# Two transformer layers in one pipeline: the preparation, the first and the last blocks rebuilt, the loop written out

**Profile.** One profiled execution on the slowest core, in us unless ns is written; L12 is line 12 of the kernel. 1 busy time (PEld: TensorE's weight loads), 2 busy tenths in 40 slices (PEclk: granted clock), 3 DMA queues, 4 the chain that ended last, 5 costly groups with the idle time before them and its releaser, 6 DMA issues.

```text
span 1102.7 us, 23080 instructions
## 1 busy us (share of the span) xinstructions
PE 935.9 (85%) x8080; PEld 679.5 (62%) x8080; DVE 784.7 (71%) x3968; ACT 472.2 (43%) x789; POOL 208.0 (19%) x159
## 2 busy tenths in 40 slices
PE   4986816899899989899999988998999897967975
PEld 4764515578567765577568755786667654744753
DVE  5154696699759975799579964997699757874212
ACT  0133413472646255553565263635563555314312
POOL 0010312230114030411041220401041302110110
PEclk8689857999999999899999998999999999989898
DMA  8360000100010012000010102100100110000000
GB/s 307 130 240 21 10 1 2 40 30 2 2 53 1 1 50 84 21 11 1 15 41 1 49 2 84 30 1 2 40 15 1 50 44 1 1 1 20 1 1 20
DMA packets 29475, 39.36 MB, mean 36 GB/s; under 512 B 4512, under 2 KB 25120, under 8 KB 28848
## 3 DMA queue, kind: packets, MB, share of 16 engines
q1 hardware_dynamic: 29360, 37.85, 10.3%
HBM read 28.34 MB, written 9.50 MB: 34 GB/s over the span
## 4 chain that ended last, share of the span: by engine, by line
PE 50%; DVE 32%; issue 8%; ACT 6%; DMA 2%; SPq 1%; POOL 1%; DVEq 0%; ACTq 0%; POOLq 0%
PE bank L1180 48%; DVE left L1047 9%; DVE top L1045 8%; DVE negm L1011 4%; DVE xh L891 3%; DVE negm L1076 2%; PE bank L1253 2%; DVE arena L1069 2%; ACT arena L778 2%; ACT arena L804 1%; DMA qk<-in_rows 1%; DVE x L973 1%; DVE arena L1038 1%; DVE vpad L1002 1%; DMA out<-x 1%
## 5 line engine op out<-in xcount | busy, mean ns | idle before, releaser
L1180 PE MATMUL bank<-w_m,arena 128*128 128x256 f32 x512 | 114.7, 385 | 2.4 <-issue 2.4
L595 POOL TENSOR_SCALAR veps<-mv 128x4 f32<-128x4 f32 (+1 forms) x33 | 7.9, 240 | 561.7 <-DVE mv L886 561.7
L1180 PEld LDWEIGHTS bank<-w_m,arena 128*128 128x128 f32 x512 | 98.2, 193 | 17.5 <-issue 3.7
L635 POOL TENSOR_TENSOR eS<-arena,top 128x1024 f32<-128x1024 f32 x32 | 61.9, 1934 | 223.5 <-DVE top L1045 223.5
L1047 DVE MATCH_REPLACE8 left<-top,arena 128x64 f32<-128x64 f32 x512 | 100.0, 215 | 0.0
L1047 DVE MATCH_REPLACE8 left<-top,left 128x64 f32<-128x64 f32 x512 | 100.0, 214 | 0.0
L759 ACT ACTIVATE arena<-bank 128x512 f32<-128x512 f32 x128 | 66.1, 603 | 69.3 <-PE bank L1180 69.3
L794 ACT ACTIVATE rden<-bank,chan 128x512 f32<-128x512 f32 x64 | 44.0, 688 | 103.1 <-PE bank L1180 82.4
L1180 PE MATMUL bank<-qr,w_m 128*128 128x512 f32 x256 | 83.3, 406 | 1.3 <-ACT qr L719 1.1
L1011 DVE TENSOR_REDUCE negm<-bank 128x4 f32<-128x512 f32 x128 | 78.7, 688 | 6.6 <-PE bank L1180 6.6
L1180 PE MATMUL bank<-qr,m_low 128*128 128x512 f32 x256 | 80.9, 398 | 0.0
(11 more groups left out here) (116 smaller groups left out, 1905.5 us busy)
## 6 DMA issues: line engine op xcount, KB each, us to landing
w_m<-in_w_m SPq DMA_DIRECT2D x4, 1024.0 KB, 5.2
kbd<-keys_by_head SPq DMA_DIRECT2D x8, 512.0 KB, 3.4
arena<-in_w_ada SPq DMA_DIRECT2D x1, 2304.0 KB
xin<-in_x SPq DMA_DIRECT2D x4, 512.0 KB, 4.1
arena<-in_w_m SPq DMA_DIRECT2D x1, 2048.0 KB, 10.3
out<-x SPq DMA_DIRECT2D x4, 512.0 KB, 2.9
gate<-gate_rows SPq DMA_DIRECT2D x12, 128.0 KB, 3.5
gated_bias<-gate_rows SPq DMA_DIRECT2D x12, 128.0 KB, 3.7
```

The costliest lines, as they stand in the source:

```text
L635: nc.gpsimd.tensor_tensor(eS[:], S[:, t, :].rearrange("p (h n) -> p h n", h=H), top[:, :, 0:1].to_broadcast([P, H, LC]), ALU.subtract).the ...
L1180: return nc.tensor.matmul(dst, lhsT, rhs, start=start, stop=stop)
```

**Timings so far.**

| stretch, us | what runs | PE busy, us | DVE busy, us | granted TensorE clock | GB/s |
|---|---|---|---|---|---|
| 0 to 25 | preparation | 10.24 | 15.66 | 0.91 | 303 |
| 25 to 50 | preparation | 22.55 | 3.80 | 0.57 | 111 |
| 50 to 75 | block 0's front begins | 21.35 | 13.97 | 0.91 | 303 |
| 125 to 150 | block 1's front, block 0's top-k | 11.00 | 22.82 | 0.80 | 11 |
| 672 to 790 | one full step | 109.55 | 93.54 | 0.97 | 21 |
| 983 to 1102.7 | drain, last part | 89.69 | 39.97 | 0.90 | 9 |

**Reference program.**

```python
m = silu(cond) @ w_ada + b_ada                       # 9 x 256 a sequence
sh_msa, sc_msa, g_msa, sh_mca, sc_mca, g_mca, sh_mlp, sc_mlp, g_mlp = split(m)
h = ln(x) * (1 + sc_msa) + sh_msa
x = x + g_msa * self_attn(h)     # rolled by 64 tokens, softmax in windows of 128
h = ln(x) * (1 + sc_mca) + sh_mca
x = x + g_mca * topk_cross(h, ctx)    # 64 keys, only the 16 best of each query and head
h = ln(x) * (1 + sc_mlp) + sh_mlp
x = x + g_mlp * ((silu(h @ w_m1a) * (h @ w_m1b)) @ w_m2)    # hidden 1024
# second layer: both inputs normalised and modulated by silu(cond) @ Wss
q  = ada_ln(x, cond) @ Wq
kv = ada_ln(ctx, cond) @ Wkv
x  = x + softmax(q k^T / 4) v @ Wp
```

**Patch.** The hardware loop goes: every step is written out, and every wait compares with a constant. The banks are handed round in one list over the whole program. The preparation is no longer ahead of block 0 but spread through its front: only the modulation of the first normalisation is computed first. Inputs are loaded in the order of their first use. The other modulations and the gates are computed with the condition as the stationary operand, as rows of 256 columns in four groups of 32 partitions, and turned by four transposes, where before each modulation column was a matmul of 4 columns. The keys in DRAM are kept as two halves by parity (128 columns a chunk) and no longer as eight masked copies (512). Values of the context are computed twice into two partition halves in place of a doubled context. The split of w_m1 into a rounded part and a rest moves from VectorE to ScalarE (rounding) and GpSimd (rest). Block 1's front has its top-k steps in another order, and the last two blocks' backs are interleaved.

```diff
-        gate_d = nc.dram_tensor("gate_rows", [2, B, 3 * C], F32, kind="Internal").ap()
+        gate_d = nc.dram_tensor("gate_rows", [2, 3, B, C], F32, kind="Internal").ap()
         mod_d = nc.dram_tensor("modulations", [P, B, 2 * NMOD * KC], F32, kind="Internal").ap()
-        kbd_d = nc.dram_tensor("keys_by_head", [2, B, P, KC * HPC * LC], F32, kind="Internal").ap()
-        vbd_d = nc.dram_tensor("values_by_pair", [2, B, P, C], F32, kind="Internal").ap()
+        kbd_d = nc.dram_tensor("keys_by_head", [2, P, KC, B, P], F32, kind="Internal").ap()
+        vbd_d = nc.dram_tensor("values_by_pair", [2, P, B, C], F32, kind="Internal").ap()
 
...
-        def passes(eng, run):
-
-            run(FILLING, -1)
-            with eng.Fori(0, B - 1) as it:
-                run(ROLLED, it)
-            run(DRAINING, B - 1)
...
+            load(cond[:], t_in["condT"], s_cond)
+            load(chan[:], t_in["chan"], s_chan)
+            load(parity[:], t_in["parity"], s_chan)
+            load_x(0)
+            load(ident[:], t_in["ident"], s_ident)
+            load(ada_first, wv("w_ada")[:, :, 0:3 * C], s_ada0)
+            load(w_qkv[:], wv("w_qkv"), s_wqkv)
+            load(rows[:].rearrange("p r n -> p (r n)"), row(0, 2, P), s_rows)
+            load(head_select[:], t_in["head_select"], s_masks)
+            load(ones_half[:].rearrange("p s n -> p (s n)"), t_in["ones_half"], s_masks)
+            load(pair_mask[:], t_in["pair_mask"], s_masks)
+            load(srcT[0], t_in["ctxT"], s_ctx)
+            load(w_kv[0], wv("w_kv"), s_kvin[0])
+            load(vrow[0], row(5, 1, P), s_kvin[0])
+            load(ctx_rows, t_in["ctx_rows"], s_ctx_rows)
+            load(ada_rest, wv("w_ada")[:, :, 3 * C:9 * C], s_ada1)
+            load(w_ss[0], wv("Wss_q"), s_ss)
+            load(w_ss[1], wv("Wss_kv"), s_ss)
+            sp.wait_ge(s_gate_zero, 1)
+            for g in range(3):
+                load(gate_in[RP * g:RP * g + B, :], t_in["gate_bias"][:, g * C:(g + 1) * C].to_broadcast([B, C]), s_gate_in)
+                load(row_in[RP * g:RP * g + B, :], row(2 + g, 1, B), s_gate_in)
...
+            load(w_kv[1], wv("Wkv"), s_kvin[1])
+            load(vrow[1], row(6, 1, P), s_kvin[1])
+            load(w_so[:], wv("w_so"), s_w[0])
+            load(w_q2[:], wv("w_q"), s_wq2)
+            load(m1_in, wv("w_m1"), s_m1_in)
+            load(w_co[:], wv("w_co"), s_w[1])
+
+            sp.wait_ge(s_keys, 1)
+            load(kbd_d[0], keys_out, s_keys_stored)
+            sp.wait_ge(s_mod1, 2)
+            load(mod_d.rearrange("p b n -> p (b n)"), mod[:].rearrange("p b s m c -> p (b s m c)"), s_mod_stored)
...
+            layer_rstd(1, 0)
+            layer_rstd(0, 0, B // 2)
+            add_bias(1, 0)
+            gate_weight(0, 0)
+            layer_rstd(2, 0)
+
+            layer_rstd(1, 1)
+            add_bias(2, 0)
+            add_bias(1, 1)
+            subtract_max(0, 0)
+            gate_weight(1, 0)
+            pool.wait_ge(s_m1_round, KC)
+            for k in range(KC):
+                nc.gpsimd.tensor_tensor(m1_low[:, k, :], m1_in[:, k, :], w_m1[:, k, :], ALU.subtract).then_inc(s_m1_split, 1)
+            subtract_max(0, 1)
+            gate_weight(2, 0)
+            subtract_max(0, 2)
+            subtract_max(0, 3)
+            layer_rstd(2, 1)
...
+            def second():
+                act.wait_ge(s_cur_middle, 16)
+                act.wait_ge(s_keys_stored, 32)
+                modulated(2, 0)
+                query(0)
+                front_in(1)
+                take_scores(0)
+                project_qk(1)
+                topk_exp(0, 0)
+                act.wait_ge(s_m1_in, 16)
+                for k in range(KC):
+                    nc.scalar.activation(w_m1[:, k, :], m1_in[:, k, :], ACT.Copy).then_inc(s_m1_round, 1)
+                window(1, 0)
...
-            def early_keys(a):
-
-                if a:
-                    dve.wait_ge(s_keys_stored, B * 16)
-                for c in range(KC):
-                    drained_wait(dve, ("kT", a, c))
-                for b in range(B):
-                    for c in range(KC):
-                        i = nc.vector.tensor_tensor(
-                            keys_out[b][:, c, :].rearrange("p (h n) -> p h n", h=HPC),
-                            keysT[:, c, b * LC:(b + 1) * LC].unsqueeze(1).to_broadcast([P, HPC, LC]),
-                            head_mask[:].unsqueeze(2).to_broadcast([P, HPC, LC]), ALU.mult)
-                    i.then_inc(s_keys, 1)
-
...
+            def early_keys(a):
+
+                if a:
+                    dve.wait_ge(s_keys_stored, 16)
+                for k in range(KC):
+                    drained_wait(dve, ("kT", a, k))
+                    i = nc.vector.tensor_tensor(
+                        keys_out[:, k].rearrange("p b (s n) -> p b s n", s=2),
+                        keysT[:, k, :].rearrange("p (b n) -> p b n", b=B).unsqueeze(2).to_broadcast([P, B, 2, LC]),
+                        parity[:].unsqueeze(1).unsqueeze(3).to_broadcast([P, B, 2, LC]), ALU.mult)
+                i.then_inc(s_keys, 1)
+
...
+            def other_modulations():
+
+                filled_wait(dve, ("modT",))
+                turned = ps(("modT",)).rearrange("p (s c m w) -> p s c m w", s=2, c=KC, w=RP)
+                for s in range(2):
+                    for c in range(KC):
+                        i = nc.vector.scalar_tensor_tensor(
+                            mod[:, :, s, MCA:NMOD, c].rearrange("p b m -> p m b"), turned[:, s, c, :, 0:B], float(s),
+                            modulation_bias(s, MCA, NMOD)[:, :, c].to_broadcast([P, NMOD - 1, B]), ALU.add, ALU.add)
+                    i.then_inc(s_mod1, 1)
+                dve.wait_ge(s_mod1, 2)
+                dve.sem_inc(drained[PLACE[("modT",)][0]], 1)
+
...
+            def first():
+                nc.vector.memset(scond[:], 0.0).then_inc(s_scond_zero, 1)
+                nc.vector.memset(vpad[:], 0.0)
+                nc.vector.memset(negm[:].rearrange("p t r n -> p (t r n)"), 0.0)
+                first_moments(0)
+                dve.wait_ge(s_chan, 32)
+                nc.vector.tensor_tensor(q_bias[:], chan[:, CB["qk"]:CB["qk"] + KC].unsqueeze(1).to_broadcast([P, 2, KC]),
+                                        parity[:].unsqueeze(2).to_broadcast([P, 2, KC]), ALU.mult).then_inc(s_q_bias, 1)
+                normalise(1, 0)
+                first_modulations()
+                dve.wait_ge(s_masks, 48)
+                nc.vector.tensor_copy(head_rows[:], head_select[:].unsqueeze(2).to_broadcast([P, RG, P])).then_inc(s_const_ready, 1)
+                dve.wait_ge(s_ctx_rows, 16)
+                moments_of(0, ctx_rows, range(B // 2))
+                moments_done(0, B // 2)
+                dve.wait_ge(s_rows, 16)
+                take_values(0, 0)
+                take_values(0, 1)
+                window_max(0, 0)
+                window_max(0, 1)
+                dve.wait_ge(s_rstd[0], 1)
+                normalise_tiles(0, ctx_rows, ctx_rows, B // 2)
+                early_keys(0)
+                window_max(0, 2)
+                window_divide(0, 0)
+                gates()
+                other_modulations()
+                window_max(0, 3)
+                early_values(0, 0)
+                window_divide(0, 1)
+                early_values(0, 1)
+                window_divide(0, 2)
+                early_keys(1)
+                window_divide(0, 3)
+                early_values(1, 0)
+                residual_moments(1, 0)
+                early_values(1, 1)
+                dve.wait_ge(s_gate_stored, 6 * 16)
+                nc.vector.memset(negm3[:].rearrange("p t r n -> p (t r n)"), 0.0)
+                normalise(2, 0, (1, 0))
+
+            def second():
+                first_moments(1)
+                normalise(1, 1, (2, 0))
+                topk(0, 0, (0, 1, 2))
+                take_values(1, 0)
+                take_values(1, 1)
+                topk(0, 0, (3,))
+                window_max(1, 0)
+                topk(0, 0, (4,))
+                window_max(1, 1)
+                topk(0, 1, (0, 1))
+                window_max(1, 2)
+                topk(0, 1, (2,))
+                window_divide(1, 0)
+                window_max(1, 3)
+                topk(0, 1, (3, 4))
+                window_divide(1, 1)
+                topk(0, 2, (0, 1))
+                window_divide(1, 2)
+                topk(0, 2, (2,))
+                window_divide(1, 3)
+                topk(0, 2, (3, 4))
+                residual_moments(1, 1)
+                topk(0, 3, (0,))
+                normalise(2, 1, (1, 1))
+                topk(0, 3, (1, 2, 3, 4))
+
...
+            def last():
+                b, c = BLOCKS - 2, BLOCKS - 1
+                cross_divide(2, b)
+                residual_moments(2, b)
+                normalise(3, b, (2, c))
+                topk(c, 0, (0,))
+                input_rest(b)
+                topk(c, 0, (1, 2, 3, 4))
```

(260 more changed lines are left out.)

1895 lines of the change are left out of this document (886 added, 1009 removed).

**After the run.** The edit saved 5.8% of the run time.

The kernel now takes 1045.27 us (median of 4 runs, 1040.88 to 1048.22) against 1109.14 us for the kernel before in the same job: a ratio of 0.9417, 95% interval 0.9377 to 0.9456.

A forecast was written before the change was run, and what follows sets the result against it. TensorE and VectorE together were taken to hold the full pipeline, waits before and after it. Gains of 24 + 10 + 14 + 7 = 55 us from 1108.5 gave 1053.5; predicted 1053 us, range 1032 to 1074.

The forecast's parts named there:

- The start: Preparation and block 0's front: projections begin near 15 us instead of 56, block 1's stage near 83 instead of 106.82; 24 us gained.
- Block 1's step: Pipeline fill: without the w_m1 split on VectorE and with top-k spread between windows, TensorE reaches the projection 10 us earlier again.
- The full steps: Full blocks: same work in straight code, the loop-start issue of 3.53 us goes three times; 2 us a block, 14 us.
- The drain: Last block's values and projection run beside the block before, putting work under its normalising waits of 4.05 us; 7 us gained.
- The other side: DRAM round trips in block 0 and late-fetched code lose the start's gain and 8 us a block: 1120 us; slower given 0.02.

**Why the prediction was right, and which of its steps were not.**

The forecast was 1053 us with 1032 to 1074; the kernel takes 1045.27 us, 5.8% less than before. The main cause is the start: TensorE reaches the second transposes of block 0, which end its front stage, at 71.36 us and not at 106.82. That is 35.5 of the 59.8 us between the two profiled executions. The other parts are 18.6 us in the six full steps and 6.0 us in the drain; the step between start and full steps, in which block 1's front runs beside block 0's top-k, gave nothing. The sum came near by luck: one term was too small and another too large by about as much.

- **The start, forecast 24 us, measured 35.5.** That the first projections would begin near 15 us was right: 15.09. Mis-sized was the preparation put into block 0's front: 25 us of TensorE were taken for it, and it was 14 us more busy time (38.5 to 52.5 us). The later modulations as rows take 1.95 us with 0.66 for their transposes, and the gates 1.0; all modulations as columns had taken 17.23 us, of which the first four columns remain with 3.55, and the gates 5.23. With the preparation put back ahead of block 0, in its new forms, the second transposes stood at 88.28 us: 18.5 us are the new forms and the loads in order of use, 16.9 the place between the windows, up to 5.8 of these owed to a shared buffer in that variant. With only the later modulations turned back into matmuls of 4 columns they stood at 81.87 us and the kernel took 1054.71 us. Form and order both count, and neither alone is the gain. The size of the old start is less sure than these figures look: a second trace with the same start, that of the old kernel with its loop written out, has the second transposes at 100.94 us, at a granted clock of 0.96 in block 0's front and not 0.89. Against it the start gained 29.6 us, still more than 24, and the new forms and loads have 12.7 of them.
- **Block 1's step, forecast 10 us, measured none.** The step of the forecast that failed is the claim that the delay by block 0's fourth and last top-k tile was already counted. It wasn't: block 1's projection came 51.7 us sooner, 16.2 more than the start had given, and then TensorE waited 17.81 us for that tile. The step's length is VectorE's, 74 us of work and some 25 of waits, in both kernels. The split of w_m1, 6.7 us of it, left VectorE for nothing. A multiplication of 1.2 us took 5.89 beside GpSimd's subtractions, a normalisation of 1.38 us took 3.40 beside an addition of GpSimd that now comes earlier, and a wait of 3.60 us for x came to light, as its load stands in the queue behind the values' store. With the split back on VectorE the step took 99.70 us against 99.94. What could be had lay in an order: with one exponential of ScalarE moved behind the last window the step took 92.5 us, and the kernel 1039.45 us.
- **The full steps, forecast 14 us, measured 18.6.** That straight code would bring the gain was right. With the loop written out alone, in the kernel before, they took 686.2 us against 701.4, within the 682.8 to 688.1 us that the new code gives from run to run; so 13.3 to 18.6 us is what the steps gained, against one trace of the old ones. The forecast took the 3.53 us of issue, a wait for nothing that the profile shows, for each of the three turns. It stands only at the second, with 2.41 us at the third, and both became 0.33 where the loop was written out. But each wait cost more than itself: the sixteen matmuls behind it took 6.45 and 5.38 us and not 3.69, at a lower granted clock (0.59 over the 6.8 us behind the first). The two turn starts make some 9.7 of the 15.2 us, an estimate from these durations. The Trainium skill, "Runtime: NRT & Kernel Launch", section "Instruction fetch mechanics", says that a taken branch out of the fetched pages stops the engine until the target has been fetched. The longest issue waits of the old full steps do stand at the start of a turn, and the first turn, which no jump back precedes, has none of them; which part is the fetch and which the register waits was not separated.
- **The drain, forecast 7 us, measured 6.0.** With the interleaving undone the drain took 195.5 us and not 188.8, and the normalising wait of 3.96 us ahead of the last MLP was back. Only that one of the drain's waits went: the ones ahead of the last query of either block are 5.60 and 3.96 us in the kernel after and were 4.07 and 4.07.
- **The other side, 1120 us,** needed round trips through DRAM to hold block 0's front and straight code to be fetched late. Neither is in the trace: the front was 6.3 us longer with the whole preparation in it, and the full steps' issue share of the chain fell from 8.3% to 3.8%.

**What to carry to other kernels.**

Ask of a preparation ahead of a pipeline which single result the first block needs; compute that, and lay the rest between the first block's windows, where idle time of the same engine pays for it. A step that one engine holds is shortened only by work or waits of that engine: follow to the last thing the step owes the next (here the fourth top-k tile), since an earlier milestone that doesn't end the step can move 16 us and bring nothing. When moving work off the busy engine to another, look at who holds what in the meantime, and at which wait the moved work was hiding. A wait at the start of a loop's turn is to be priced with the slower matmuls behind it.

**What the runs showed of the hardware.**

A multiplication on VectorE with two inputs in SBUF (128x1024 fp32), 1.23 us elsewhere, took 5.89 us where it met two subtractions of GpSimd (4.6 us each), and ended 1.08 us after the second. It was recorded from 102.44 us, in the last 0.3 us of the first subtraction, and the second, recorded from 102.64, ran to its end before it. With the preparation put ahead of block 0 the same operations met a little differently: the multiplication, recorded 0.19 us before the first subtraction's end, took 1.27 us, and the second subtraction took 5.53 us in place of 4.6. The Trainium skill, "SBUF — State Buffer", section "SBUF: two separate sides", calls the port pair that the two engines share an exclusive lock, for a VectorE operation with two SBUF inputs against a GpSimd operation that reads SBUF: whichever starts first has it for the whole instruction and the other blocks. The trace agrees in that one of the two waits for the other to end and they don't share; that the earlier start wins it does not show, as the multiplication's record begins first in both cases.

Matmuls of 4 columns with full weights are slow for TensorE at either clock: some 0.11 us a pass at the full 2.4 GHz (the later modulations as columns, first 3.6 us) and 0.21 us at the lower 1.2 GHz (the kernel before, 80 passes in 17.23 us at a granted clock of 0.50). In the kernel before the clock had fallen ahead of them, while TensorE waited 5.32 us for a load:

```profile
21.00:22.30 1.30, 0.00 (x0) 0.00 (x0) 1.30 (x3) 0.00 (x0) 0.00 (x0) 0.50 1.06 378
22.37:26.00 3.63, 3.63 (x17) 3.63 (x18) 2.97 (x7) 0.00 (x0) 0.00 (x0) 0.50 1.07 363
```

It stayed there through all 80 passes, with TensorE busy without a gap, and block 0's front then ran at 0.89. In the kernel after with only the later modulations as columns it fell from 1.00 to 0.53 after 3.6 us of such matmuls, with no wait ahead of the fall. With these as rows, 25 to 50 us ran at 1.00.

The Trainium skill, "TensorE: Matmul & The Clock Gate", section "LDWEIGHTS (loading the stationary operand)", says that a weight load's time goes by its columns and not by its rows. The trace agrees in part: the loads of 128 columns were busy for 17.14 of the 17.23 us, 0.33 us each, and the loads of 4 columns behind them took 0.13 us each. No run here varies the rows alone.
